# Attention layers: output quads turned in 32x32 blocks on VectorE, and the small work placed in other slots

## The diff under test

The quads no longer go through ScalarE and TensorE: VectorE turns `o_ps` into SBUF in 32x32 blocks, so that tokens lie on partitions within each block, and takes the reciprocals. GpSimd scales, subtracts the second map, packs, and squares. VectorE turns the packed result back; the squares are summed over the four partition groups by four narrow matmuls with `sel`. The normalised rows are made by ScalarE as scale and shift, in two pieces, where GpSimd made them. The slots of nearly all the small work change. The order of heads in the weights changes to fit.

```diff
+QUAD_TURNS = (18, 32, 46, 60)
 # TensorE
-                for a in range(QT):
-                    last = tr(work3[:, a, :], oT_raw[:, q % 2, a * P:(a + 1) * P], ident[:])
-                last.then_inc(oq_ready, 1)
...
-            def turn_o(itt, free, value):
...
+            def sum_parts(itt, free, value):
+                pe.wait_ge(sq_done, itt + 1)
...
+                for r in range(4):
+                    last = mm(work_ps[SQ * r:SQ * r + SQ, 0:QT], sel[:], partial[:].rearrange("p (a r) -> p r a", r=4)[:, r, :],
+                              start=True, stop=True)
 # order of TensorE's small work: slot numbers
-  15 turn_quad 3, 18 turn_x, 22 turn_o, 25 project q, 28 project_o, 33 project k, 36/39/57 turn_quad 0/1/2, 41 turn_h
+  15 sum_parts, 17 project_o, 24 turn_x, 27 project q, 31 project k, 39 turn_h
 # ScalarE
-            def copy_quad(it, q):
-                nc.scalar.copy(oT_raw[:, q % 2, :], o_ps[:]).then_inc(o_copied, 1)
+            def norm_x(itt, tiles):
...
+                for a in tiles:
+                    last = A(xn[:, a, :], x1[:, a, :], ACT.Identity, bias=shift[:, a:a + 1], scale=rstd[:, a:a + 1])
 # VectorE
-                V.reciprocal(rz[:, q % 2, :, :], src[:, :, :, E]).then_inc(rz_done, 1)
-                V.tensor_tensor(dst, src[:, :, :, 0:E], rz[:, q % 2, :, :].unsqueeze(3).to_broadcast([P, QT, 4, E]),
-                                ALU.mult).then_inc(oq_taken, 1)
+            def turn_quad(it, q):
+                dve.wait_ge(pv_done, it * STEPS + 4 * (q + 1))
+                dve.wait_ge(mul_done, count(it * 4 + q - 1))
+                V.transpose(o_turn[:, q % 2].rearrange("p b w -> p (b w)"), o_ps[:]).then_inc(o_copied, 1)
...
+                V.transpose(o_back[:], o_pack[:].rearrange("p b i e -> p (b i e)")).then_inc(ot_ready, 1)
...
+                V.tensor_scalar(sumsq[:], work_ps[:, 0:QT], 1.0 / D, RMS_EPS, ALU.mult, ALU.add).then_inc(ms_done, 1)
 # GpSimd, order in an item
-  split_maxima 1, prepare, combine, root_mean, split_projection q, norm_x, split_projection k, split_maxima 0, add_bias
+  split_maxima 1, root_mean, constants, combine 0, root_x, combine 1, split_maxima 0, split_projection q, k,
+  residual, add_bias, combine 2, combine 3, square
```

More of the change, by code:

```diff
@@ L38 @@
 PAIRS = GROUPS // 2
+SQ = 32
+BLOCKS = TOK // SQ
 HALF = P // 2
@@ L102, in blocks @@
         m_parts = sb("m_parts", [P, 2, PARTS, 32], BF16)
[L104 to L109, removed]
+        o_turn = sb("o_turn", [P, 2, BLOCKS, SQ])
+        rz = sb("rz", [P, 2, BLOCKS])
+        o_part = sb("o_part", [P, 2, BLOCKS, E])
+        o_pack = sb("o_pack", [P, BLOCKS, 2, E])
+        o_sq = sb("o_sq", [P, BLOCKS, SQ])
+        o_back = sb("o_back", [P, TOK])
+        partial = sb("partial", [P, BLOCKS])
+        sel = sb("sel", [P, SQ])
         sumsq = sb("sumsq", [P, QT])
@@ L124, in blocks @@
         xn = sb("xn", [P, QT, D])
+        nmean = sb("nmean", [P, QT])
+        shift = sb("shift", [P, QT])
         oT = sb("oT", [P, TOK])
@@ L324, in weigh_values @@
                 for j in range(4):
-                    last = mm(o_ps[32 * j:32 * j + VW, :], v_ops[par][:, kt, (4 * q + j) // 2, :],
+                    last = mm(o_ps[32 * j:32 * j + VW, :], v_ops[par][:, kt, 4 * (q // 2) + j, :],
                               probs[:, s % 4, j, :], start=kt == 0, stop=kt == 3)
                 last.then_inc(pv_done, 1)
-            def turn_quad(it, q, free, value):
-                pe.wait_ge(o_copied, it * 4 + q + 1)
+            def sum_parts(itt, free, value):
+                pe.wait_ge(sq_done, itt + 1)
+                pe.wait_ge(const_ready, 5)
                 pe.wait_ge(free, count(value))
-                for a in range(QT):
-                    last = tr(work3[:, a, :], oT_raw[:, q % 2, a * P:(a + 1) * P], ident[:])
-                last.then_inc(oq_ready, 1)
+                for r in range(4):
+                    last = mm(work_ps[SQ * r:SQ * r + SQ, 0:QT], sel[:], partial[:].rearrange("p (a r) -> p r a", r=4)[:, r, :],
+                              start=True, stop=True)
+                last.then_inc(su_ready, 1)
             def values(iv, free, value):
@@ L374, in turn_h @@
             def turn_h(itt, free, value):
-                pe.wait_ge(xn_done, QT * (itt + 1))
+                pe.wait_ge(xn_done, itt + 1)
                 pe.wait_ge(free, count(value))
@@ L401, in between @@
                 if n in DOWN_SLOTS and tail_end:
-                    down(it - 2, wt[par], DOWN_SLOTS.index(n), v_done if maxima else oq_taken, it + 2 if maxima else 4 * it - 1)
+                    down(it - 2, wt[par], DOWN_SLOTS.index(n), v_done if maxima else u_in_done, it + 2 if maxima else HT * (it - 1))
                 if n == 15 and tail:
[L404 to L420, removed]
+                    sum_parts(it - 1, x2_done if tail_end else v_done, it - 1 if tail_end else it + 2)
+                if n == 17 and tail:
+                    project_o(it - 1, w, ms_done, it)
+                if n == 24 and projections:
+                    turn_x(it + 2, x1_done if tail else v_done, it if tail else 2)
+                if n == 27 and projections:
+                    project(it + 2, 0, xt_done, it + 3)
+                if n == 31 and projections:
+                    project(it + 2, 1, q_out, it + 3)
+                if n == 39 and tail:
+                    turn_h(it - 1, k_out if projections else x1_done, it + 3 if projections else it)
                 if n in UP_SLOTS and tail:
@@ L428, in between @@
                 if n == 61 and projections:
-                    values(it + 2, oq_taken, it * 4 + 3)
+                    values(it + 2, u_in_done if tail else k_out, HT * it if tail else it + 3)
             def item(it, par):
@@ L456, in _ @@
             for a in range(QT):
[L457 to L460, removed]
+                down(last - 1, wt[0], a, u_in_done, HT * last)
+            sum_parts(last, x2_done, last)
+            project_o(last, wt[1], ms_done, ITEMS)
             turn_h(last, x1_done, ITEMS)
@@ L504, in scale_o @@
                 act.wait_ge(t_loaded, 32 * (itt + 1))
-                A(oT[:], work_ps[:], ACT.Copy, scale=w[:, RW0:RW0 + 1]).then_inc(ot_done, 1)
+                act.wait_ge(wo_ready, itt)
+                A(oT[:], o_back[:], ACT.Copy, scale=w[:, RW0:RW0 + 1]).then_inc(ot_done, 1)
+            def norm_x(itt, tiles):
+                if tiles[0] == 0:
+                    act.wait_ge(rs_done, 2 * (itt + 1))
+                    act.wait_ge(x1_done, itt + 1)
+                    act.wait_ge(ht_ready, itt)
+                for a in tiles:
+                    last = A(xn[:, a, :], x1[:, a, :], ACT.Identity, bias=shift[:, a:a + 1], scale=rstd[:, a:a + 1])
+                if tiles[-1] == QT - 1:
+                    last.then_inc(xn_done, 1)
             def affine_h(itt, w):
@@ L526, in item @@
                     exps(it, m)
-                    if m in (19, 35, 51):
-                        copy_quad(it, m // 16 - 1)
                     if m == 0 and maxima and tail:
                         keep_values(it + 1, 1 - par)
-                    if m == 1 and tail:
-                        copy_quad(it - 1, 3)
-                    if m == issued(18) - 1 and projections:
+                    if m == issued(8) - 1 and tail:
+                        scale_o(it - 1, w)
+                    if m == issued(25) - 1 and projections:
                         copy_x(it + 2)
-                    if m == issued(22) - 1 and tail:
-                        scale_o(it - 1, w)
-                    if m == issued(26) - 1 and projections:
+                    if m == issued(28) - 1 and projections:
                         keep_projection(it + 2, 0)
-                    if m == issued(34) - 1 and projections:
+                    if m == issued(32) - 1 and projections:
                         keep_projection(it + 2, 1)
-                    if m == issued(41) - 1 and tail:
+                    if m == issued(35) - 1 and tail:
+                        norm_x(it - 1, (0, 1))
+                    if m == issued(37) - 1 and tail:
+                        norm_x(it - 1, (2, 3))
+                    if m == issued(40) - 1 and tail:
                         affine_h(it - 1, w)
@@ L556, in _ @@
             last = ITEMS - 1
-            copy_quad(last, 3)
             scale_o(last, wt[1])
+            norm_x(last, (0, 1, 2, 3))
             affine_h(last, wt[1])
@@ L582, in turn_maxima, with invert, turn_back, mean_squares @@
                 V.transpose(mxT[:, f, :], mx[:, f, :]).then_inc(mxt_done, 1)
-            def normalise(it, q):
-                src = work_ps[:].rearrange("p (a j w) -> p a j w", a=QT, j=4)
-                dve.wait_ge(oq_ready, it * 4 + q + 1)
-                V.reciprocal(rz[:, q % 2, :, :], src[:, :, :, E]).then_inc(rz_done, 1)
[L589 to L592, removed]
-                V.tensor_tensor(dst, src[:, :, :, 0:E], rz[:, q % 2, :, :].unsqueeze(3).to_broadcast([P, QT, 4, E]),
```

(156 more changed lines are left out.)

22 lines of the change are left out of this document (6 added, 16 removed).

## What the kernel has to compute

```python
h = tokens(x); h = h + attn0(layernorm(h)); h = h + ffn0(layernorm(h))   # not touched
h = h + L1_attn(layernorm(h))          # 16 sequences of 512 tokens, D=128, 4 layers: 64 items
...
def layer(xc, p):                      # H = 8 heads, 2 maps each, F = 8, E = 16
    qs = (xc @ wq.T).reshape(B, S, H, 2, F)
    ks_ = (xc @ wk.T).reshape(B, S, H, 2, F)
    scores = jnp.einsum('bqhif,bkhif->ibhqk', qs, ks_) * F ** (-0.5)
    atts = jax.nn.softmax(scores, axis=-1)
    att = atts[0] - dw * atts[1]
    vs = (xc @ wv.T).reshape(B, S, H, D // H)
    o = jnp.einsum('bhqk,bkhe->bqhe', att, vs)
    o = o / jnp.sqrt(jnp.mean(o * o, axis=(-2, -1), keepdims=True) + RMS_EPS) * rw
    xa = (o.reshape(B, S, D) @ wo.T + bob) * (1.0 - dw)
    xc = xa + xc
    h = _layernorm(xc, g1, bn1)
    h = jax.nn.gelu(h @ w1.T + bb1, approximate=False)
    return h @ w2.T + bb2 + xc
```

## The kernel as it stood

| | |
|---|---|
| time, median of 3 runs | 4391.9 us (4384.26 to 4408.08) |
| the profiled execution | 4390.89 us, span 4389.1 us |
| TensorE busy | 4021.4 us (92%) |
| VectorE busy | 3456.1 us (79%) |
| ScalarE busy | 3326.7 us (76%) |
| GpSimd busy | 1892.8 us (43%) |
| row maxima, VectorE L576 | 4096 of 683 ns |
| exponentials, ScalarE L477 | 4096 of 604 ns |

### Profiler output for the unedited kernel

One profiled execution on the slowest core, in us unless ns is written; L12 is line 12 of the kernel. 1 busy time (PEld: TensorE's weight loads), 2 busy tenths in 40 slices (PEclk: granted clock), 3 DMA queues, 4 the chain that ended last, 5 costly groups with the idle time before them and its releaser, 6 DMA issues. The chain is left out here.

```text
span 4389.1 us, 78304 instructions
## 1 busy us (share of the span) xinstructions
PE 4021.4 (92%) x24466; PEld 1442.0 (33%) x24466; DVE 3456.1 (79%) x7264; ACT 3326.7 (76%) x6031; POOL 1892.8 (43%) x2761
## 2 busy tenths in 40 slices
PE   4888869999999999999999999999999999999943
PEld 2333322333333333333333333333333333333323
DVE  3777748888888888888888888888888888888629
ACT  1676726888888888888888888888888888888833
POOL 7766322444444433343333333433333334334348
PEclk6887958999999999999999999999999999999965
DMA  4333122223222222222232223222222222222112
GB/s 119 96 87 98 57 84 73 91 91 92 92 91 90 90 90 91 90 91 92 92 92 92 92 91 92 92 92 91 92 91 92 91 92 91 90 90 90 52 56 67
DMA packets 393301, 386.63 MB, mean 88 GB/s; under 512 B 109431, under 2 KB 346527, under 8 KB 391175
## 3 DMA queue, kind: packets, MB, share of 16 engines
q1 hardware_dynamic: 386743, 369.03, 27.2%
q0 software_dynamic: 6144, 12.60, 1.1%
HBM read 234.80 MB, written 146.53 MB: 87 GB/s over the span
## 5 line engine op out<-in xcount | busy, mean ns | idle before, releaser
L576 DVE TENSOR_REDUCE mx<-s_ps 128x1 f32<-128x512 f32 x4096 | 2614.9, 683 | 584.3 <-PE s_ps L313 574.2
L477 ACT ACTIVATE probs<-st_ps 128x512 f32<-128x512 f32 x4096 | 2242.3, 604 | 612.1 <-PE st_ps L301 601.5
L313 PE MATMUL s_ps<-k_ops,q_ops 48*128 48x512 bf16 x4096 | 1296.7, 387 | 16.9 <-DMA k_ops<-scr_k 1.9
L301 PE MATMUL st_ps<-q_ops,k_ops 51*128 51x512 bf16 x4096 | 1204.7, 384 | 22.8 <-ACT probs L477 20.3
L325 PE MATMUL o_ps<-probs,v_ops 128*32 128x512 f32 x8192 | 1094.1, 606 | 0.0
L301 PEld LDWEIGHTS st_ps<-q_ops,k_ops 51*128 51x128 bf16 x4096 | 273.3, 94 | 1155.3 <-ACT probs L477 994.9
L716 POOL CAST m_parts<-mxT 128x32 bf16<-128x32 f32 x128 | 26.9, 210 | 1030.9 <-DVE mxT L582 1030.9
L313 PEld LDWEIGHTS s_ps<-k_ops,q_ops 48*128 48x128 bf16 x4096 | 311.2, 93 | 371.5 <-DVE mx L576 306.6
L746 POOL TENSOR_SCALAR o_neg<-o_norm,ndw 128x512 f32<-128x512 f32 x64 | 99.7, 1558 | 577.8 <-DVE o_norm L593 577.8
L385 PE MATMUL work_ps<-hT,wt 128*128 128x512 f32 x512 | 290.1, 649 | 30.4 <-ACT hT L509 27.7
L393 PE MATMUL work_ps<-wt,u 128*128 128x128 f32 x2048 | 297.7, 289 | 4.7 <-ACT u L520 4.7
(11 more groups left out here) (200 smaller groups left out, 4479.6 us busy)
## 6 DMA issues: line engine op xcount, KB each, us to landing
scr_q<-parts SPq DMA_DIRECT2D x384, 128.0 KB, 1.8
scr_k<-parts SPq DMA_DIRECT2D x384, 128.0 KB, 1.8
q_ops<-scr_q SPq DMA_DIRECT2D x512, 96.0 KB, 2.2
k_ops<-scr_k SPq DMA_DIRECT2D x512, 96.0 KB, 2.3
wt<-in_w_tail SPq DMA_DIRECT2D x64, 708.0 KB, 4.8
xs<-x_hist SPq DMA_DIRECT2D x64, 256.0 KB, 2.8
xt<-x_hist SPq DMA_DIRECT2D x64, 256.0 KB, 2.7
x_hist<-x SPq DMA_DIRECT2D x64, 256.0 KB, 2.1
```

The costliest lines, as they stand in the source:

```text
L301: mm(st_ps[t % 3][:], k_ops[par][rows, g // 2, kt * P:(kt + 1) * P], q_ops[par][rows, g // 2, :], start=True, stop=True).then_inc(st_ready, 1)
L313: mm(s_ps[t % 3][:], q_ops[par][rows, g // 2, qt * P:(qt + 1) * P], k_ops[par][rows, g // 2, :], start=True, stop=True).then_inc(s_ready, 1)
L477: A(probs[:, s % 4, n % 4, :], st_ps[t % 3][:], ACT.Exp, scale=SCALE).then_inc(exp_done, 1)
L576: V.reduce_max(mx[:, f, c:c + 1], s_ps[t % 3][:], AX.X).then_inc(s_taken, 1)
```

## Measured

Change in run time: +8.4%.

The changed kernel takes 4769.2 us (4766.78 to 4769.28), the kernel before 4395.42 us: ratio 1.0843, 95% interval 1.0826 to 1.0859. It is 374 us slower, nearly all of it in the attention layers: from the first transposed score to the last they took 3511.7 us before and 3881.0 after, 5.8 us more for each of the 64 items.

A forecast was written before the change was run, and what follows sets the result against it. TensorE, busy 490 of 500 us in the attention layers, was taken as the bound: 3.2 us of transposes less 0.6 of sum matmuls, 2.6 us, cut to 1.9 per item, 120 us over 63 items; 4275 us, range 4200 to 4365.

The forecast's parts named there:

- The late queue will only eat slack.: At the item's end: the maxima's issuing ends 4.3 us before the next item's first load; a shorter item eats that.
- VectorE, closer to full, will hold TensorE at the new hand-overs: Attention items: VectorE, from about 45.4 to 47.3 us per item, delays TensorE, so not all 2.6 us come back.
- TensorE sets the pace: Attention layers: TensorE, busy 490 of 500 us, bounds the time; 2.6 us relieved per item give 1.9 us.
- Sizes: Estimates per item: VectorE's turns near 683 ns each, ScalarE's four pieces 1.2 us, four sum matmuls under 0.6 us.
- The strongest way to the other side: Attention items: VectorE's waits do not shrink, its extra 1.9 us per item is added, about 4510 us; slower given 0.10.

## Looking back

### Why the prediction was wrong

The forecast was a gain of 120 us; measured was a loss of 374 us. The main cause is where the change puts the work, not the work: with all its instructions kept and only their places in the queues and slots moved, the kernel took 4359.7 us instead of 4769.2, and 4397 before the change.

- **"The late queue will only eat slack."** This is the step that failed worst. The prediction saw that both splits of the projections now run behind the maxima of slot 36, and that the transfers follow, and read a slack of 4.3 us, less the landing, up to the next item's first load. With the hand-overs below it let this trim the gain by 0.7 us per item. Two things were wrong. What needs the maxima is the next item's first transposed score, not that load: in the item that it read, this score began 2.7 us after the issuing ended (2100.09 less 2097.38), and in the kernel after, where TensorE stood waiting for just this transfer, the score began 1.6 us after the end of issuing (2023.95 less 2022.34). So some 1.1 us were there to eat, an estimate from these times. And it never asked how much later the chain would begin. In the trace of before, the stores of k's parts begin 37.3 us after the first turn of the maxima in an item (2084.86 less 2047.57); after, 44.1 us (2070.01 less 2025.88). That is 6.8 us later, in part perhaps because the slots ahead of them had become slower. The maxima of the next item stand behind these stores in the one DMA queue. Over the whole run TensorE's matmuls stood waiting for them 2 times before, 1.4 us in all, and 62 times after, 210.8 us in all. Moving only this transfer ahead in the queue brought 4570.8 us, 198 us less. Putting only GpSimd's new order into the kernel before cost 335 us (4734.3 us), with that wait as the only new one.

- **The clock was left out.** In the wait the granted clock fell from 1.00 to 0.50, 2.4 to 1.2 GHz, and stayed down some 5 us into the item. Dummy matmuls in the wait kept it at 1.00 and brought 100 us (4668.9 us) with the waiting itself left in. The Trainium skill, page "TensorE: Matmul & The Clock Gate", section "HAM oscillation — how this bites in real kernels", describes this: a DMA wait in every pass of a loop throttles the array again in every pass. The trace agrees, with the clock at 0.70 and then 0.50 in the four microseconds around the end of the wait. What a dip without that wait costs stays open. With the transfer moved ahead the clock still touched 0.50 at the item's start, and eight matmuls took 2.08 us there; doubling the scores of the last slots raised the mean clock from 0.98 to 0.99 but added work too, and left the time at 4572 us. The fastest order still had a mean clock of 0.98.

- **"VectorE, closer to full, will hold TensorE at the new hand-overs".** Right that they would cost, far too small, and for another reason than a fuller VectorE. With the transfer already moved, TensorE waited in 1000 us 15.4 us for the turned quads, 15.9 for the new rows, 11.2 for the normalised rows and 16.8 for VectorE's maxima. Starting the turns of the quads one slot earlier and the readers of the rows two slots later brought 4481.2 us; making ScalarE's pieces two slots earlier and turning their result two slots earlier again, so that the first MLP product finds its input ready, brought 4359.7 us. So 211 us, more than moving the late maxima brought, came back from slots alone.

- **"TensorE sets the pace", so 2.6 us relieved are worth 1.9.** Wrong, and the base of the whole sum. With 15 of the 20 transposes taken out of the kernel before and nothing added, the time fell by 29 us, 0.45 us per item, for transposes that had kept TensorE busy some 1.6 us. TensorE's busy share stayed at 489 us in 500. The share read as proof of a bound did not move when the work went, so it could not prove one. The Trainium skill, page "Perfetto Trace Analysis", section "Identifying the Most-Contended Engine", says that matmul busy share is not a good measure of how close a kernel is to its roofline; the trace agrees, with 98% in both. Part of the time, it seems, went to the score tiles of the next item: they overlapped less and were busy 0.9 us more per item. Why they did stays open: TensorE's waits for the exponentials were 4.6 and 4.5 us in 1000, not longer.

- **Sizes.** VectorE's turn at 706 ns was put near 683, right. ScalarE's four pieces keep it busy 1.7 us per item, not 1.2, and the four sum matmuls cost 0.25 us, not up to 0.6; no row stood behind either estimate. GpSimd's new work was no limit by its amount (167 us of 500).

- **The strongest way to the other side** was named as VectorE's extra 1.9 us added to every item, 4510 us. By its busy share and the length of an item VectorE did get about 1.2 us per item more (45.8 before, 47.0 after, an estimate). But it was busy 388 us of 500 after, less than the 417 before, and with other slots it did the same work in a kernel of 4359.7 us, so its load was not the cause. What was missing is that tight order, not load, can cost more than the whole change moves.

The parts do not simply add: the late maxima cost 335 us alone in the kernel before, and 198 us in the changed one. That the tight slots hide a part of them there is argued, not shown.

### What to carry to other kernels

When a change moves work on an engine that is mostly idle, follow what that work feeds to the next wait of the busy engine, in time and in the order of every queue on the way, and subtract the slack there: an engine at 40% can still be late. Measure that slack to the instruction that needs the data. A busy share of 98% is not a bound; take some of its work out and time it before building a sum on it. Give each hand-over between engines room on both sides, from writer to reader; here moves of one or two slots brought 211 us. Read the list of waits again after each move, since one loosened can tighten the next: the looser turn of the normalised rows made the first MLP product wait 22.1 us in 1000.

### What the runs showed of the hardware

A piece of 128x128 through ScalarE took 486 ns where a copy of 128x512, four times as wide, took 594 in the kernel before; the operations differ, but four such pieces, busy 1.74 us, take nearly three times the one wide copy. VectorE turned a 128x512 bank from PSUM into SBUF in 706 ns, near its 679 for a row maximum of the same size. The granted clock of TensorE fell from 1.00 to 0.50 in a wait of 4.4 us, and eight matmuls took 2.07 us behind it instead of 1.16. Four transposes of 128x128 in a row were busy 0.63 us, one alone 0.31, so leaving out three of four saved half.
